# Batch-by-batch order in two mixture fronts and the tail of the heads, single-head score banks in the causal stage

## The edit

Stages 1 and 3 get a hand-written order in which VectorE routes and places a batch before it scales the batch after the next. The number of repeated matmuls that follow (`WARM`) goes from 32 to 22. A table load ahead of stages 1 and 3 is left out. In stage 2 the last output projection takes seven of its eight terms ahead, in a bank of its own, and the norm behind it goes batch by batch. In stage 6 the scores have three banks, each handed over by head, with one activation per head; the maxima have four banks. The last store goes by batch.

```diff
             if p == 3 and 2 in phases:
+                return POST_BANKS[c]              # ((0, 3), (1, 4), (5, 7), (6, 2))
 ...
-                if c == 0 and p not in early:
-                    pe.wait_ge(x_done, at[p])
+                if c == 0 and p not in early and not (p == 3 and 2 in phases):
+                    pe.wait_ge(x_done, at[p] - 1 if p == 1 else at[p])
 ...
-        WARM = {1: 32, 3: 32}
+        WARM = {1: 22, 3: 22}
 ...                                               # moe_pe
-                for step in range(NB + 3):
-                    if step < NB:
-                        center(step)
-                    if 0 <= step - 1 < NB:
-                        variance(step - 1)
-                    if 0 <= step - 2 < NB:
-                        logits(step - 2)
-                    if 0 <= step - 3 < NB:
-                        ranks(step - 3)
+                center(0)
+                center(1)
+                variance(0)
+                variance(1)
+                logits(0)
+                center(2)
+                ranks(0)
+                logits(1)
+                variance(2)
+                center(3)
+                ranks(1)
+                logits(2)
+                variance(3)
+                ranks(2)
+                logits(3)
+                ranks(3)
 ...                                               # moe_act
-                for step in range(NB + 3):
-                    if step < NB:
-                        square(step)
-                    if 0 <= step - 1 < NB:
-                        roots(step - 1)
-                    if 0 <= step - 2 < NB:
-                        high_rows(step - 2)
-                    if 0 <= step - 3 < NB:
-                        weight(step - 3)
+                square(0)
+                square(1)
+                roots(0)
+                roots(1)
+                for c in range(NB):
+                    high_rows(c)
+                    weight(c)
+                    if c + 2 < NB:
+                        square(c + 2)
+                        roots(c + 2)
 ...                                               # moe_dve
-                for step in range(NB + 2):
-                    if step < NB:
-                        scaled(step)
-                    if 0 <= step - 1 < NB:
-                        route(step - 1)
-                    if 0 <= step - 2 < NB:
-                        place(step - 2)
+                scaled(0)
+                for c in range(NB):
+                    route(c)
+                    if c + 1 < NB:
+                        scaled(c + 1)
+                    place(c)
 ...                                               # heads_pe, last batch of project_out
-                pe.wait_ge(a_at_done, PAIRS * (b + 1))
+                    if b == NB - 1 and a in (0, PAIRS - 1):
+                        pe.wait_ge(a_at_done, PAIRS * b + (PAIRS if a else PAIRS - 1))
 ...                                               # heads_pe, norm behind the heads
-            pe.wait_ge(a_z_done, NB + 1)
-            norm_pe(pe, norm_of["post"][0], xn)
+            def center(c):
+                pe.wait_ge(a_z_done, NB + (c == NB - 1))
 ...
+            center(0)
+            center(1)
+            variance(0)
+            center(2)
+            variance(1)
+            center(3)
+            variance(2)
+            variance(3)
 ...                                               # heads_act, norm behind the heads
-            norm_act(act, k, True, False, lns)
+            square(0)
+            square(1)
+            root(0)
+            square(2)
+            root(1)
+            square(3)
+            root(2)
+            root(3)
 ...                                               # causal stage
-        O_BANK, JOB_BANKS = 6, (4, 5, 7)
+        O_BANK, ST_BANKS, JOB_BANKS = 6, (0, 1, 2), (3, 4, 5, 7)
 ...                                               # causal_pe, scores
-                if u >= 2:
-                    pe.wait_ge(c_exp_done, u - 1)
-                for i, bank in enumerate(st_banks(pair)):
-                    ins = nc.tensor.matmul(P[:, bank, 0:w], ...)
-                ins.then_inc(c_st_ready, 1)
+                for h in (2 * pair, 2 * pair + 1):
+                    u = 4 * n + h
+                    if u >= 3:
+                        pe.wait_ge(c_exp_done, u - 2)
+                    nc.tensor.matmul(P[:, ST_BANKS[u % 3], 0:w], ...).then_inc(c_st_ready, 1)
 ...                                               # causal_act, exponent
-                nc.scalar.activation(c_pt[:, n % C_RING, 2 * pair:2 * pair + 2, 0:w], P[:, 2 * pair:2 * pair + 2, 0:w],
-                                     ACT.Exp, scale=float(HD1) ** -0.5).then_inc(c_exp_done, 1)
+                for h in (2 * pair, 2 * pair + 1):
+                    u = 4 * n + h
+                    act.wait_ge(c_st_ready, u + 1)
 ...
+                    nc.scalar.activation(c_pt[:, n % C_RING, h, 0:w], P[:, ST_BANKS[u % 3], 0:w],
+                                         ACT.Exp, scale=float(HD1) ** -0.5).then_inc(c_exp_done, 1)
 ...                                               # the last store
-            sp.wait_ge(x_done, NB * len(phases) + 1)
-            sp.dma_start(out, x[:, :, :]).then_inc(stored, 16)
-            sp.wait_ge(stored, 16)
+            for c in range(NB):
+                sp.wait_ge(x_done, NB * (len(phases) - 1) + 2 + c)
+                sp.dma_start(out[:, c, :], x[:, c, :]).then_inc(stored, 16)
+            sp.wait_ge(stored, 16 * NB)
 ...
-                if p and p < 5:
+                if p in (2, 4):
                     nc.scalar.preload_act_table_set(EXP_LN)
```

More of the change, by code:

```diff
@@ L673, in hybrid @@
         EARLY = 3
+        POST_BANKS, LAST_OUT = ((0, 3), (1, 4), (5, 7), (6, 2)), 2
         early = [p for p in layers if p in EARLY_STAGES and p - 1 in phases]
         def front_banks(p, c):
+            if p == 3 and 2 in phases:
+                return POST_BANKS[c]
             return ((6, 7), (2, 3), (6, 7), (3, 5))[c] if p == 5 and p in early else (c, 4 + c)
@@ L1383, in project_out @@
             def project_out(b):
-                bank_free("out", b)
-                pe.wait_ge(a_at_done, PAIRS * (b + 1))
+                if b < NB - 1:
+                    bank_free("out", b)
                 for a in range(PAIRS):
-                    ins = nc.tensor.matmul(P[:, MISC, :], wo_w[:, 128 * a:128 * a + 128], a_at[:, a, :],
+                    if b < NB - 1 and a == 0:
+                        pe.wait_ge(a_at_done, PAIRS * (b + 1))
+                    if b == NB - 1 and a in (0, PAIRS - 1):
+                        pe.wait_ge(a_at_done, PAIRS * b + (PAIRS if a else PAIRS - 1))
+                    ins = nc.tensor.matmul(P[:, MISC if b < NB - 1 else LAST_OUT, :], wo_w[:, 128 * a:128 * a + 128], a_at[:, a, :],
                                            start=a == 0, stop=a == PAIRS - 1)
@@ L1409, in heads_pe, with variance @@
                     denominators(den_step(s))
-            pe.wait_ge(a_z_done, NB + 1)
-            norm_pe(pe, norm_of["post"][0], xn)
+            k = norm_of["post"][0]
+            def center(c):
+                pe.wait_ge(a_z_done, NB + (c == NB - 1))
+                nc.tensor.matmul(P[:, POST_BANKS[c][0], :], center_w[:, :], xn[:, c, :], start=True, stop=True)\
+                  .then_inc(xc_ready, 1)
+            def variance(c):
+                pe.wait_ge(sq_ready, NB * k + c + 1)
+                nc.tensor.matmul(P[:, POST_BANKS[c][1], :], mean_w[:, :], sq[:, c, :], start=True, stop=True)\
+                  .then_inc(var_ready, 1)
+            center(0)
[6 more added lines that the diff above has]
+            variance(3)
         def heads_act(act, p):
@@ L1482, in heads_act, with square, root @@
             k, singles, boths, lns = norm_of["post"]
-            norm_act(act, k, True, False, lns)
+            def square(c):
+                act.wait_ge(xc_ready, NB * k + c + 1)
+                nc.scalar.activation(sq[:, c, :], P[:, POST_BANKS[c][0], :], ACT.Square).then_inc(sq_ready, 1)
+            def root(c):
+                act.wait_ge(var_ready, NB * k + c + 1)
+                nc.scalar.activation(rstd[:, c, :], P[:, POST_BANKS[c][1], :], ACT.Ln, scale=1.0, bias=const(K_LN))\
+                  .then_inc(ln_ready, 1)
+                act.wait_ge(ln_ready, NB * lns + c + 1)
+                nc.scalar.activation(rstd[:, c, :], rstd[:, c, :], ACT.Exp, scale=-0.5).then_inc(rstd_ready, 1)
+            square(0)
[6 more added lines that the diff above has]
+            root(3)
         def heads_pool(pool, own, p):
@@ L1559, in residual @@
                 xb = xn[:, b, :]
-                nc.vector.scalar_tensor_tensor(out=xb, in0=P[:, MISC, :], scalar=a_bo, in1=xb,
+                nc.vector.scalar_tensor_tensor(out=xb, in0=P[:, MISC if b < NB - 1 else LAST_OUT, :], scalar=a_bo, in1=xb,
                                                op0=ALU.add, op1=ALU.add).then_inc(a_z_done, 1)
@@ L1576, in heads_dve @@
```

(51 more changed lines are left out.)

## The computation

```python
x = x + ffn0(layernorm(x))      # stages 1 and 3: rmsnorm, router, top 2 of 8 experts, silu(up) * gate, down
def attn0(x):                   # stage 2: x + attn0(layernorm(x))
    w = softmax(Q @ K.T * (SCALE * adaptive_scale))
    y = x + (w @ V) @ Wo.T + bo
    return (y - mean(y)) / sqrt(var(y) + EPS) * gamma + beta
def attn1(x):                   # stage 6: x + attn1(layernorm(x))
    scores = where(causal_mask, -1e6, Q @ K.T * scale)
    return softmax(scores) @ V @ Wo + bo
```

## Baseline

| what | value |
|---|---|
| median of three runs | 1609.35 us (1605.63 to 1614.46) |
| profiled execution, its own time | 1609.43 us |
| its span | 1607.7 us |
| PE busy | 1315.1 us (82%) |
| DVE busy | 966.8 us (60%) |
| ACT busy | 901.4 us (56%) |
| POOL busy | 805.4 us (50%) |
| L1155 POOL, rows to slots, all four mixtures | x128, 126.2 us busy |
| L2124 DVE, causal row maxima | x256, 110.4 us busy |
| L2026 ACT, causal exponents, first to last start | x128, 1282.1 to 1441.1 us |
| L1457 ACT, an exponent of 128x512 | 595 ns mean |

### Its profile

The page is one execution under the profiler, slowest core; times in us unless marked ns, Lnnn a source line. Parts: engine busy times, 40 slices in busy tenths (PEclk is TensorE's granted clock), DMA queues, the critical chain, the costliest instruction groups (busy, mean ns, idle before and its releaser), DMA issues.

```text
span 1607.7 us, 26372 instructions
## 1 busy us (share of the span) xinstructions
PE 1315.1 (82%) x8624; PEld 679.9 (42%) x8624; DVE 966.8 (60%) x1916; ACT 901.4 (56%) x1643; POOL 805.4 (50%) x751
## 2 busy tenths in 40 slices
PE   4566677977999999999877896784896888884696
PEld 1222245863223223232233685342784333332585
DVE  4999893755654645546344577545453787747353
ACT  6988642545665665656550455632683466662483
POOL 0777454642765755656607462015584033335484
PEclk8899979989999999999987998896898899995798
DMA  9999913249999500000021222001222012211233
GB/s 263 166 68 175 24 37 115 74 111 182 61 167 98 2 1 1 1 1 1 1 105 48 70 72 71 1 14 40 72 71 67 13 41 53 53 48 47 64 81 102
DMA packets 240613, 107.83 MB, mean 67 GB/s; under 512 B 108642, under 2 KB 232162, under 8 KB 239460
## 3 DMA queue, kind: packets, MB, share of 16 engines
q1 hardware_dynamic: 230500, 85.55, 39.2%
q0 software_dynamic: 9984, 20.60, 3.8%
HBM read 35.79 MB, written 68.21 MB: 65 GB/s over the span
## 4 chain that ended last, share of the span: by engine, by line
PE 60%; DVE 16%; POOL 6%; issue 5%; ACT 5%; DMA 4%; SPq 2%; DVEq 0%; POOLq 0%; ACTq 0%
PE P L527 14%; PE P L1372 8%; PE P L1356 5%; POOL s_slots L1155 4%; DVE WK L462 4%; PE P L963 3%; PE P L1331 3%; DVE WK L2124 3%; PE P L984 2%; PE P L962 2%; PE P L964 2%; PE P L1387 2%; PE P L1380 2%; PE P L1893 2%; PE P L1948 2%
## 5 line engine op out<-in xcount | busy, mean ns | idle before, releaser
L1170 POOL DMA_INDIRECT s_outs<-WK x184 | 220.9, 1201 | 142.1 <-ACT WK L1054 102.3
L1508 POOL TENSOR_TENSOR WK<-WK 128x1024 f32<-128x1024 f32 x96 | 226.2, 2356 | 58.3 <-ACT WK L1457 57.9
L1548 DVE TENSOR_REDUCE y<-P 128x2 f16<-128x1024 f32 x128 | 157.6, 1231 | 150.9 <-PE P L1331 150.9
L1155 POOL DMA_INDIRECT s_slots<-WK x128 | 126.2, 986 | 133.7 <-DVE WK L839 98.0
L527 PE MATMUL P<-WK,w_hl 128*128 128x256 f16 (+1 forms) x1380 | 174.8, 281 | 3.9 <-issue 1.3
L1457 ACT ACTIVATE WK<-P 128x512 f32<-128x512 f32 x256 | 138.9, 595 | 50.6 <-PE P L1359 50.6
L527 PEld LDWEIGHTS P<-WK,w_hl 128*128 (+1 forms) x1380 | 133.8, 106 | 30.2 <-issue 12.4
L1372 PE MATMUL P<-WK 128*64 128x512 f32 x512 | 138.1, 618 | 0.2 <-ACT WK L1457 0.2
L962 PE MATMUL P<-w_hl,WK 128*128 (+1 forms) x644 | 124.2, 222 | 8.0 <-DVE WK L1119 7.6
L2124 DVE CUSTOM_DVE_ANT_0 WK<-P,WK 128x128 bf16<-128x128 f32 (+3 forms) x256 | 110.4, 487 | 27.6 <-PE P L1910 27.5
L2026 ACT ACTIVATE WK<-P 128x1024 f32<-128x1024 f32 (+3 forms) x128 | 87.3, 707 | 70.5 <-PE P L1934 70.4
(11 more groups left out here) (273 smaller groups left out, 2818.6 us busy)
## 6 DMA issues: line engine op xcount, KB each, us to landing
s_slots<-blank SPq DMA_DIRECT2D x4, 10270.0 KB, 80.1
WK<-s_slots SPq DMA_DIRECT2D x92, 130.0 KB
WK<-s_outs SPq DMA_DIRECT2D x32, 256.0 KB, 4.9
c_bounce<-raw SPq DMA_DIRECT2D x16, 256.0 KB, 2.0
s_outs<-WK POOLq DMA_INDIRECT x184
s_slots<-WK POOLq DMA_INDIRECT x128, 2.3
raw<-in_f_up SPq DMA_DIRECT2D x1, 2048.0 KB, 7.7
raw<-in_f_down SPq DMA_DIRECT2D x1, 2048.0 KB, 11.9
```

The lines of the kernel that those rows point to most:

```text
L1155: nc.gpsimd.indirect_dma_start(s_slots[q], bass.IndirectOffsetOnAxis(ap=s_pos[:, t, i:i + 1], axis=0), rows_u[:, t, i, :], None).then_inc( ...
L1170: nc.gpsimd.indirect_dma_start(s_outs, bass.IndirectOffsetOnAxis(ap=blk_u[:, slot, t, TOK_SLOT:TOK_SLOT + 1], axis=0), s_o[:, ring, t, :], ...
L1508: nc.gpsimd.tensor_tensor(a_sum[:, g % 2, :, :], first, a_pt[:, m % PBUF, :, :], ALU.add)\
L1548: nc.vector.tensor_reduce(out=a_nm[:, g % 2, t, 0:65:64], in_=P[:, 0:2, :], op=ALU.max, axis=AX.X, negate=True).then_inc(a_max_done, 1)
```

## Expected

The prediction took GpSimd's 32 back-to-back indirect writes to set the end of stages 1 and 3. Stage 1 4, stage 3 10, causal loop 5 and store 2 sum to 21 us, giving 1588 us, range 1575 to 1600.

## On the chip

Run time went down by 1.3%.

The changed kernel takes 1591.0 us (median of four runs, 1589.13 to 1594.63) against 1611.9 us for the kernel before beside it. The ratio is 0.9869 with a 95% interval of 0.9845 to 0.9894: 20.9 us less, where 21 us and 1588 us were forecast. The profiled execution has a span of 1589.4 us, 18.3 us under the one of before.

What follows compares the result with a forecast made beforehand.

Steps and rivals of the forecast that it cites:

- The store: Last store, at the end of the span: with only the last quarter behind the last sum, it gives 2 us.
- The first placing sets the writes: Stages 1 and 3: GpSimd's 32 indirect writes start when the first batch is placed; new order gains 4 us in each.
- Whatever brings the first batch forward brings the expert blocks forward by as much: Stages 1 and 3: writes run back to back, about 1.26 us apart, so expert blocks gain the first batch's full advance.
- The tail of stage 2: Stage 2's end: seven projection terms no longer waiting give 2 us; norm by batch and dropped table load about 5 us.
- The causal loop: Causal loop: a fourth maxima bank removes some of TensorE's 30.6 us wait, giving 5 us, 0.3 us per group of heads.
- The way to the other side: Causal loop: if ScalarE paced it, single-head exponents would add 22 us, giving about 1615 us; slower by over 0.5%: 0.03.

## Afterwards

### Why the sum held and which of its terms did not

The main cause of the measured 20.9 us is that GpSimd's indirect writes start earlier in the two mixture stages, by 5.6 us in stage 1 and 20.8 us in stage 3 between the trace of the kernel before and that of the changed one. (There are eight traces: one of each of these two, and one of each of six variants that hold only a part of the change or leave a part out.) GpSimd issues the 32 writes of a stage back to back, 1.26 us apart, so their start carries the whole program behind them. With the new fronts alone the kernel took 7.0 us less (0.21 to 0.62%), with the new tail of stage 2 alone 8.2 us less (0.2 to 0.75%), with the causal part alone 1.3 us less, within its uncertainty. The store, which was not run alone, is worth 2.2 us by the distance from the last turning of results to the end (12.4 to 12.7 us in the four traces with it, 14.5 to 15.2 in the four without). These add up to 18.7 us, which agrees with 20.9 within the intervals; 15.2 of them are the fronts and the tail, the two parts that bring the writes forward.

That the forecast of 21 us came within 0.1 us of the median is luck in part. Between the two traces the program was 19.8 us ahead where stage 4 begins, against the 14 us that the forecast had up to there; stage 4 then lost 5.1 us that the sum did not have, and the causal stage gave 2.8 us of its 5. These misses nearly cancel.

- **The first placing sets the writes (forecast: 4 us in each of stages 1 and 3).** Right, and somewhat more. From first scaling to first write the old order took 15.0 to 16.6 us in stage 1 in three traces, the new one 10.2 to 11.0 in five; in stage 3 it fell from 14.8 to 16.5 us (three traces) to 10.05 to 10.81 (five).
- **"Whatever brings the first batch forward brings the expert blocks forward by as much".** This step failed in stage 1. The expert blocks began 7.2 us behind the end of the writes in the three traces with the old order, and 9.0 to 10.2 us in the five with the new one. So 1.8 to 3.0 us of the earlier start were lost again. The loading of stage 2's weights starts at 240.7 to 243.6 us in the eight traces, so the change does not bring it forward; the last writes used to follow that load and now fall into it. The last write's transfer took 4.38 to 5.29 us in the five traces with the new order and 2.32 to 2.48 in the three with the old one. With either order the three writes issued in the first 3.4 us of the load took 6.1 to 6.6 us (median) to land, so it is the load that slows them. A kernel with the load moved was not tried. By "DMA: Bandwidth & Descriptors" of the Trainium skill (Queues, rings and completion order) each DMA engine serves its queues in turn and takes a whole packet from one before it goes to the next. The trace of the kernel before agrees in kind: from 242 to 244 us 22 packets of the load's queue, some 12 KB each, stand in it and none of the writes' queue.
- **The tail of stage 2 (forecast: 2 us for the projection, 5 us for norm and table load).** The mechanism was right and the size low for the profiled execution. (With the 4 us of its own front these terms make 11 us for stage 3, where the sum took 10.) The tail gave 10.1 us there, of which 3.8 are clock: the last denominators took 1.08 us instead of 1.98 and the projection 7.13 instead of 10.02. In the eight traces the projection took 8.5 to 10.2 us where an idle stands before it and 7.1 to 9.3 where none does. With the projection waiting for all its terms again, the tail took 3.6 us more in the trace. So the traces suggest that the idle costs clock, but the ranges overlap, and one program gave 7.13 and 9.34 us without an idle just ahead.
- **The causal loop (forecast: 5 us).** This term was sized too high. From the first causal exponent to stage 7's first write the stage gave 2.1 us, from 173.9 to 171.8 us (means of four traces with the old stage and three with the new). I counted 5 us of TensorE's wait of 30.6 us for a maxima bank as time to be had. The wait did fall, to 4.8 us, but the fourth maxima bank was taken from the scores: with three score banks instead of four TensorE waits 43.5 us for ScalarE, where it waited 13.7. With the hand-over by head and only three banks for the maxima the stage took 174.5 us in one trace, so the fourth bank gives about 3 us and the hand-over nothing.
- **The way to the other side (22 us more of ScalarE).** It did not come. The lengths of the exponents, added up, did grow by 22.7 us (256 of 442 ns on the mean against 128 of 707), but neighbours overlap, and ScalarE's busy time in them grew only from 87.3 to 94.6 us, by 7.3 us. Two of 512 and four of 384 columns took 2.85 us together. By "VectorE: DVE Perf Modes" of the Trainium skill (The TRN2 errata) a ScalarE read from PSUM has a fixed part of 172 cycles at 1.2 GHz; an estimate from it is 128 x 0.143 = 18 us. The trace shows less than half of that, and the measurement decides.
- **The store (forecast: 2 us).** Right: 2.4 us between the two traces, 2.2 us over all eight.
- **What the sum left out.** Stage 4 took 107.9 us in the profiled execution of after and 102.8 before, and so hid 5 us of the gain in the traces. The program of stage 4 is the same. Over all traces it took 102.6 to 103.9 us in three with the old fronts and 103.9 to 107.9 in five with the new ones. The granted clock parts them: in the second part of the stage, behind its first 38.6 us, it was 0.89 to 0.91 in four of these five and 0.95 to 0.96 in the other four traces. The new fronts do not fix the loss, since the full change with its causal part put back is the same program as far as this stage and took 103.9 us at 0.95. That they make it likelier is suggested by the granted clock of whole executions: 0.9105 on the mean of ten of the kernel with the new fronts alone, 0.9140 on the mean of 25 of the kernel before beside it. Part of that difference can be the repeated matmuls left out; the cause stays open.

### What to carry to other kernels

Where a serial stretch (here 32 writes at 1.26 us) begins with the first of several batches, order the program for the first batch, even at the cost of the others, and then look at which transfers the earlier start now meets. A wait of tens of us that one more buffer removes need not be time gained, as another wait in the same in-order program can take its place (here 43.5 us for ScalarE); price the place that the buffer is taken from. Two traces of the same program can differ by several us in stages that no one touched, so read a part's worth from the distance between its own first and last event, over several traces.

### What the runs showed of the hardware

- TensorE's granted clock behind the same idle of 2.14 us was not the same in each execution: the last denominators of stage 2 took 1.08 us in five traces (granted clock 1.00 in that of after) and 1.97 to 1.98 in three (0.50 in that of before). The full change and the kernel with the causal stage put back are the same program up to there, with 1.08 and 1.97; so are the kernel before and the one with the new causal stage alone, with 1.98 and 1.08.
- Doubling the number of activations on the same columns cost ScalarE 8% of busy time (87.3 to 94.6 us).
- An indirect write took 6.1 to 6.6 us (median) to land when it was issued in the first 3.4 us of a load of 2 MB, and 2.3 to 2.5 us when none was in flight, in all eight traces.
